# A two-layer graph attention kernel: the adjacency masks are transposed by DMA from SBUF to SBUF instead of on TensorE

## The chip, the core and the metric

The program runs on one core of one Trainium2 chip. The time is the device time of one execution in microseconds. The kernel before took 982.52, 982.70 and 984.24 us in three runs; the median is 982.7 us. One further execution was profiled.

## What is computed

The input is 16 graphs, each with 512 nodes of 256 features and a 0/1 adjacency matrix of 512x512. Every graph goes through one single-head attention layer (layer 0), a residual and a layer norm, then a four-head attention layer, an ELU, a one-head attention layer, a residual and a layer norm.

```python
# layer 0
Wh = h @ W;  s_i = Wh @ a1;  s_j = Wh @ a2
e = leaky(s_i[:, :, None] + s_j[:, None, :])
e = where(adj > 0, e, -9e15)
attention = softmax(e, axis=1)            # over the first node index
x = layernorm(x + leaky(attention @ Wh))
# layers 1 and 2
mask = (adj > 0) | eye(N)
e = leaky_relu(asrc[:, :, None, :] + adst[:, None, :, :])
e = where(mask, e, -1e9)
attn = softmax(e, axis=1)
out = einsum('bsdh,bshf->bdhf', attn, x @ W) + b
# layer 1: 4 heads, concat, elu; layer 2: 1 head
x = layernorm(x + layer2(elu(layer1(x))))
```

## The kernel before

The order of the work is written out by hand. One loop runs over steps t, and each engine has its own `step(t)` that lists what it does in that step for several graphs at once: layer 0 for graph t or t-1, the projection of layer 1 for t-2, the heads for t-3, layer 2 for t-4 and t-5. So a graph takes six steps, and from step 4 to step 15 every step holds work of every stage. Engines wait for one another on semaphores; each engine runs its own list strictly in order.

PSUM is a ring of eight banks (`Ring`). TensorE takes the next bank for each result, and before it writes it waits until the consumer of the bank's previous use, eight uses earlier, has freed it. `full_for` waits for a filled bank and `emptied` for a freed one.

The part that the change touches is the mask. `make_mask` (VectorE, L771) turns the int32 adjacency of a graph into a bf16 tile `mask` of 128x4x512, with 0 at an edge and -9e15 elsewhere. Layer 0 needs its transpose. `mask_rows` (TensorE, L216) transposes it as 16 blocks of 128x128 into two banks, `mask_T_low` (ScalarE, L565) copies one bank and `mask_T_high` (VectorE, L778) the other into `mask_T`. `masked0` (VectorE, L788) then adds `mask_T` to a row of scores in bank `s_row` and takes the maximum, four instructions and four accumulator reads. Its result feeds `shift_0` (ScalarE, L583), which `neg_shift_0` and `exp0` need. In ScalarE's list `shift_0` stands ahead of `expo(t - 4, LAST, 0)` and `expo(t - 4, LAST, 1)` (L657, L660), the exponentials of layer 2, and TensorE's `product2(t - 4, 0)` (L345) needs both. `self_mask` and `self_mask_T` on GpSimd clear the diagonals of both tiles for layers 1 and 2, a step later; `maxima` (L876) uses `mask_T` there.

SyncE issues all DMAs in one list: per step `load_x` (L414, waits until layer 0 of two graphs ago has used its `x_t` buffer), `load_adj` (L421, waits for the mask of the graph before, because there is one `adj_t` buffer) and `store` (L427).

Of the kernel before, what the change touches and what calls it, by code (L numbers as in the profile page):

```python
# [55 lines left out]
def build(nc, x, adj, w0, a0, w1, src1, dst1, b1, w2, src2, dst2, b2, out):  # L56
# [13 lines left out]
    STEPS = G + 5  # L70
# [4 lines left out]
    with ExitStack() as ctx:  # L75
# [7 lines left out]
        ident_b = sb("ident_b", [P, P], BF16)  # L83
# [60 lines left out]
        x_in, adj_in, out_stored = sem("x_in"), sem("adj_in"), sem("out_stored")  # L144
# [20 lines left out]
        POOL_CONSTS, THROUGH = 11, 2 * KF * H + 2 * KH  # L165
# [20 lines left out]
        def _(pe):  # L186
# [19 lines left out]

            def mask_rows(g, i):
                if not live(g):
                    return
                pe.wait_ge(mask_ready, nth(1, g, 0))  # L210
                u = take("maskT", g, i)
                rows = u.bank[:].bitcast(BF16).rearrange("p (b n) -> p b n", b=2)
                for j in range(2):
                    d = 2 * i + j
                    for b in range(NB):
# [133 lines left out]
            def step(t):  # L349
                product2(t - 5, 1)  # L350
# [6 lines left out]
                a_row(t - 3, 0)  # L357
                hid_rows(t - 4, 2)
                b_row(t - 3, 0)
                hid_rows(t - 4, 3)  # L360
                a_row(t - 3, 1)
                b_row(t - 3, 1)
                product2(t - 5, 3)
                a_row(t - 3, 2)
                wa0_rows(t)
                xl2_block(t - 4, 0)
                b_row(t - 3, 2)
                xl2_block(t - 4, 1)
                gather0(t - 1, 0)
                c_row(t - 3, 0)  # L370
                xl2_block(t - 4, 2)
                x1_rows(t - 2, 0)
                a_row(t - 3, 3)
                xl2_block(t - 4, 3)
                b_row(t - 3, 3)
                x1_rows(t - 2, 1)
                b_row(t - 4, LAST)
                c_row(t - 3, 1)
                a_row(t - 4, LAST)
                gather0(t - 1, 1)  # L380
                head(t - 3, 0, 0)
                c_row(t - 3, 2)
                head(t - 3, 0, 1)
                c_row(t - 3, 3)
                head(t - 3, 1, 0)
                xl1_half(t - 2, 0, 0)
                head(t - 3, 1, 1)
                mask_rows(t, 0)
                xl1_half(t - 2, 0, 1)
                mask_rows(t, 1)  # L390
                s_row(t)
                c_row(t - 4, LAST)
                xl1_half(t - 2, 1, 0)
                head(t - 3, 2, 0)
                hidden0(t - 1, 0)
                xl1_half(t - 2, 1, 1)
                hidden0(t - 1, 1)
                head(t - 3, 2, 1)
                xl1_half(t - 2, 2, 0)
                head(t - 3, 3, 0)  # L400
                product2(t - 4, 0)
                head(t - 3, 3, 1)
# [5 lines left out]
        def _(sp):  # L408
            def load_x(g):
# [4 lines left out]
                sp.dma_start(x_t[g % 2][:], x[g].rearrange("(b p) n -> p b n", p=P)).then_inc(x_in, 16)  # L414
# [143 lines left out]
        def _(act):  # L558
            def mask_T_low(g):
                if not live(g):  # L560
                    return
# [501 lines left out]
```

## Time and profile before

| | before |
|---|---|
| median of 3 runs | 982.7 us |
| profiled execution, its own time | 983.39 us |
| span of the profiled execution | 981.7 us |
| mean granted TensorE clock | 0.981 |
| busy: TensorE matmul / VectorE / ScalarE / GpSimd | 923.2 / 810.3 / 739.4 / 420.3 us |

The profiled execution is 0.7 us above the median of the runs, and 1.7 us of its own time lie outside the span. A busy share is an average over the filling of the pipeline, the twelve full steps and the draining. "[0.40 <-PE bank L274]" behind a row means that the engine sat idle for 0.40 us before this instruction and that a TensorE result of line 274 ended the wait. A DMA's landing is the time from its issue until its data is there.

### The profile page before, as it was taken

How to read it: one execution, taken by the hardware profiler on the slowest of the kernel's cores; microseconds unless marked ns; L12 is line 12 of the kernel's file. 1: busy time of each engine (PE TensorE's matmuls, PEld its weight loads, DVE VectorE, ACT ScalarE, POOL GpSimd, SP SyncE). 2: the span in 40 equal slices, each digit the busy share in tenths (PEclk: the TensorE clock that was granted, in tenths of full speed). 3: DMA queues.
4: the chain of work that ended last, by engine and by line, in shares of the span. 5: the costliest groups of instructions: out<-in, count | busy, mean ns of one | idle time of the engine just before them, and what ended most of it. 6: DMA issues, size and time to landing. Idle time of an engine off the chain costs nothing.

```text
span 981.7 us, 16706 instructions
## 1 busy us (share of the span) xinstructions
PE 923.2 (94%) x5824; PEld 790.1 (80%) x5824; DVE 810.3 (83%) x2200; ACT 739.4 (75%) x1441; POOL 420.3 (43%) x319
## 2 busy tenths in 40 slices
PE   1688999999999999999999999999999999999984
PEld 1356879888897988889798888979798897999863
DVE  4659797898989889898989989898998988697953
ACT  2449797879788787978878797887878798587842
POOL 1018072534618253451815345281635528181811
PEclk9789999999999999999999999999999999999996
DMA  7011201002020200202020020202002000000001
GB/s 241 6 59 65 65 2 65 1 2 86 1 86 2 68 19 1 87 1 86 2 86 2 1 87 1 87 1 86 2 1 86 2 22 1 22 2 22 2 22 44
DMA packets 28676, 37.38 MB, mean 38 GB/s; under 512 B 944, under 2 KB 20016, under 8 KB 28592
## 3 DMA queue, kind: packets, MB, share of 16 engines
q1 hardware_dynamic: 28592, 36.31, 11.4%
q8 instruction: 47, 0.77, 0.3%
q14 instruction: 37, 0.30, 0.1%
HBM read 27.92 MB, written 8.39 MB: 37 GB/s over the span
## 4 chain that ended last, share of the span: by engine, by line
PE 88%; DVE 5%; ACT 3%; issue 2%; POOL 1%; DMA 1%; SPq 0%; POOLq 0%; ACTq 0%; DVEq 0%
PE bank L311 22%; PE bank L196 12%; PE bank L334 11%; PE bank L274 11%; PE bank L233 11%; PE bank L345 10%; PE bank L247 5%; PE bank L323 3%; PE bank L216 2%; PE bank L258 1%; DVE junk L876 1%; DMA hid_T<-in_L_gnn_a_dram 1%; POOL logit L497 1%; DVE logit L888 1%; DVE attn L788 1%
## 5 line engine op out<-in xcount | busy, mean ns | idle before, releaser
L497 POOL TENSOR_TENSOR logit<-logit,mask 128x1024 f32<-128x1024 f32 x160 | 339.7, 2137 | 149.0 <-ACT logit L640 149.0
L311 PEld LDWEIGHTS bank<-xl,logit 128*128 128x128 f32 x2048 | 245.3, 192 | 12.4 <-issue 6.2
L311 PE MATMUL bank<-xl,logit 128*128 128x129 f32 x2048 | 249.1, 275 | 0.9 <-ACT logit L660 0.8
L640 ACT ACTIVATE logit<-bank,xl 128x512 f32<-128x512 f32 x320 | 197.1, 702 | 42.7 <-PE bank L196 42.7
L876 DVE CUSTOM_DVE_ANT_0 junk<-bank,mask_T 128x512 bf16<-128x512 f32 x320 | 200.8, 682 | 2.1 <-PE bank L196 2.1
L888 DVE TENSOR_TENSOR logit<-logit,bank 128x1024 f32<-128x1024 f32 x160 | 191.6, 1207 | 7.2 <-PE bank L196 4.4
L233 PE MATMUL bank<-attn,xs 128*128 128x512 f32 x256 | 119.3, 610 | 21.2 <-ACT xs L603 21.2
L274 PE MATMUL bank<-w_t,x1T 128*128 128x258 f32 (+1 forms) x512 | 134.4, 386 | 0.0
L345 PE MATMUL bank<-xl,logit 128*128 128x257 f32 x512 | 124.1, 387 | 4.0 <-ACT logit L660 4.0
L334 PE MATMUL bank<-w_t,hid_T 128*128 128x259 f32 x512 | 122.5, 382 | 0.0
L345 PEld LDWEIGHTS bank<-xl,logit 128*128 128x128 f32 x512 | 95.7, 194 | 16.7 <-ACT logit L660 4.5
L657 ACT ACTIVATE logit<-logit 128x1024 f32<-128x1024 f32 x80 | 84.6, 1058 | 31.8 <-DVE logit L888 31.5
L233 PEld LDWEIGHTS bank<-attn,xs 128*128 128x128 f32 x256 | 48.7, 196 | 71.6 <-issue 48.9
L669 ACT ACTIVATE hid<-bank,rden 128x128 f32<-128x128 f32 x256 | 77.1, 359 | 34.4 <-DVE rden L896 34.3
L334 PEld LDWEIGHTS bank<-w_t,hid_T 128*128 128x128 f32 x512 | 92.5, 190 | 11.7
L274 PEld LDWEIGHTS bank<-w_t,x1T 128*128 128x128 f32 x512 | 89.9, 190 | 10.2 <-issue 0.5
L196 PE MATMUL bank<-ident,xl 128*128 128x128 f32 x640 | 92.5, 273 | 2.3 <-DVE xl L857 1.7
L857 DVE TENSOR_TENSOR xl<-bank,bias_t 128x258 f32<-128x258 f32 (+1 forms) x128 | 53.0, 425 | 48.6 <-PE bank L274 48.6
L517 POOL TENSOR_TENSOR rstd<-var_eps,minus_half 128x4 f32<-128x4 f32 x16 | 16.3, 1017 | 179.6 <-DVE var_eps L941 179.6
L660 ACT ACTIVATE logit<-logit 128x1024 f32<-128x1024 f32 x80 | 84.5, 1056 | 3.4 <-DVE logit L888 3.3
L196 PEld LDWEIGHTS bank<-ident,xl 128*128 128x128 f32 x640 | 74.9, 136 | 10.4 <-DVE xl L857 2.5
L511 POOL TENSOR_TENSOR rstd<-var_eps,minus_half 128x4 f32<-128x4 f32 x16 | 16.1, 1009 | 154.0 <-DVE var_eps L832 154.0
(80 smaller groups left out, 1254.0 us busy)
## 6 DMA issues: line engine op xcount, KB each, us to landing
adj_t<-in_adj_dram SPq DMA_DIRECT2D x16, 1024.0 KB, 7.0
x_t<-in_x_dram SPq DMA_DIRECT2D x16, 512.0 KB, 3.8
out_dram<-out_t SPq DMA_DIRECT2D x16, 512.0 KB, 6.0
w_t<-in_L_gnn_W_dram SPq DMA_DIRECT2D x3, 256.0 KB, 7.0
w_t<-in_L_gnn_W_dram SPq DMA_DIRECT2D x1, 512.0 KB, 7.0
hid_T<-in_L_gnn_a_dram SPq DMA_DIRECT2D x1, 256.0 KB, 6.8
hid_T<-in_L_gnn_att_src_dram SPq DMA_DIRECT2D x1, 256.0 KB, 7.6
hid_T<-in_L_gnn_att_dst_dram SPq DMA_DIRECT2D x1, 256.0 KB, 7.3
```

The lines of the kernel that those rows point to most:

```text
L196: last = nc.tensor.transpose(u.bank[:, b * P:(b + 1) * P], cols[b].broadcast_to([P, P]), ident[:])
L233: last = nc.tensor.matmul(u.bank[:], xs[:, b, k * P:(k + 1) * P], attn0[g % 2][:, b, :], start=(b == 0), stop=(b == NB - 1))
L274: last = nc.tensor.matmul(u.bank[:, 0:n], x1T[:, k, q * P:(q + 1) * P], w1_t[:, k, cols], start=(k == 0), stop=(k == KF - 1))
L311: last = nc.tensor.matmul(u.bank[:, j * D1:(j + 1) * D1], logit[n][:, k, q * P:(q + 1) * P], xl1[g % 2][:, k, n * D1:(n + 1) * D1], start= ...
L334: last = nc.tensor.matmul(u.bank[:, 0:W2], hid_T[:, k, q * P:(q + 1) * P], w2_t[:, k, :], start=(k == 0), stop=(k == KH - 1))
L345: last = nc.tensor.matmul(u.bank[:, 0:F + 1], logit[LAST][:, k, q * P:(q + 1) * P], xl2[:, k, 2:], start=(k == 0), stop=(k == NB - 1))
L497: nc.gpsimd.tensor_tensor(logit[n][:, b, :], logit[n][:, b, :], mask[g % 4][:, b, :], ALU.add).then_inc(masked_ready[layer], 1)
L640: last = nc.scalar.activation(logit[n][:, b, :], u.bank[:], ACT.Prelu, bias=a_col(g, n, b), alpha=SLOPE)
L657: nc.scalar.activation(t, t, ACT.Exp)
L660: nc.scalar.activation(t, t, ACT.Exp).then_inc(exp_ready[of_head(n)], 1)
L876: last = nc.vector.tensor_tensor_reduce(junk[:, b, :], u.bank[:], mask_T[g % 4][:, b, :], 1.0, LOWEST, ALU.add, ALU.max, top[:, n, b:b + 1])
L888: nc.vector.tensor_tensor(t, t, row, ALU.subtract)\
```

## The change

The sixteen TensorE transposes per graph, the ScalarE copy and the VectorE copy go. SyncE issues four DMA transposes per graph instead, each from one 128x512 part of `mask` to a 128x4x128 part of `mask_T`; they are queued behind the load of the next graph's adjacency, which is now issued ahead of `load_x`. `masked0` and `self_mask` wait for the four DMAs to land. The bf16 identity is no longer built. The steps are renumbered on every engine.

```diff
-    STEPS = G + 5
+    STEPS = G + 6
...
-            def mask_rows(g, i):
-                ...
-                        last = nc.tensor.transpose(rows[:, j, b * P:(b + 1) * P],
-                                                   mask[g % 4][:, b, d * P:(d + 1) * P], ident_b[:])
-                last.then_inc(u.full, 1)
...
+            def turn_mask(g):
+                if not live(g):
+                    return
+                sp.wait_ge(mask_ready, nth(1, g, 0))
+                if g >= 4:
+                    ring.emptied(sp, "a_row", g - 4, LAST)
+                for b in range(NB):
+                    sp.dma_start_transpose(mask_T[g % 4][:, :, b * P:(b + 1) * P],
+                                           mask[g % 4][:, b, :]).then_inc(maskT_in, 16)
...
             load_x(1)
             load_adj(1)
+            turn_mask(0)
             for t in range(2, G + 6):
+                load_adj(t)
+                turn_mask(t - 1)
                 load_x(t)
-                load_adj(t)
                 store(t - 6)
...
             def self_mask(g):
-                ring.full_for(pool, "maskT", g, 1)
+                pool.wait_ge(maskT_in, nth(16 * NB, g, 16 * NB - 1))
...
-            def mask_T_low(g):
-                ...
-                nc.scalar.copy(mask_T[g % 4][:, 0:2, :],
-                               u.bank[:].bitcast(BF16).rearrange("p (b n) -> p b n", b=2)).then_inc(u.free, 1)
...
-            def mask_T_high(g):
-                ...
-                nc.vector.tensor_copy(mask_T[g % 4][:, 2:4, :],
-                                      u.bank[:].bitcast(BF16).rearrange("p (b n) -> p b n", b=2)).then_inc(u.free, 1)
...
             def masked0(g):
-                ring.emptied(dve, "maskT", g, 0)
-                ring.emptied(dve, "maskT", g, 1)
+                dve.wait_ge(maskT_in, nth(16 * NB, g, 16 * NB - 1))
...
             def step(t):
-                leaky(t - 3, 0, 0)
-                hid_cols(t - 4, 2)
+                leaky(t - 4, 0, 0)
+                hid_cols(t - 5, 2)
```

On TensorE, in a full step, the two groups of mask transposes stood in the middle of the heads and the projection. Before (L311 are the heads, L274 the projection of layer 1, L196 rows spread from single columns):

```order
L311 MATMUL bank<-xl_0,logit 128x129 x8
L216 MATMUL bank<-ident_b,mask 128x128 x8
L274 MATMUL bank<-w_t,x1T 128x266 x2
L216 MATMUL bank<-ident_b,mask 128x128 x8
L196 MATMUL bank<-ident,s 128x128 x4
L196 MATMUL bank<-ident,shift 128x128 x4
L274 MATMUL bank<-w_t,x1T 128x258 x2
```

The same place now, where the heads are L297, the projection L260 and the spread rows L195:

```order
L297 MATMUL bank<-xl_0,logit 128x129 x8
L260 MATMUL bank<-w_t,x1T 128x266 x2
L195 MATMUL bank<-ident,s 128x128 x4
L195 MATMUL bank<-ident,shift 128x128 x4
L260 MATMUL bank<-w_t,x1T 128x258 x2
```

The two L216 groups are gone and nothing else has moved. That holds for the whole program: on TensorE, VectorE, ScalarE and GpSimd the lists of before and of now are the same, instruction for instruction, once the mask transposes, the two copies and the identity's cast are struck out. The renumbering of the steps changes where a step begins, not the order.

On VectorE, the end of the stretch from `make_mask` to `masked0` in a full step stood like this before, with the semaphores that each row waits for (L888 subtracts the shift from the logits, L857 takes the projection out of PSUM):

```order
L888 TENSOR_TENSOR logit<-logit,bank 128x1024 [waits bank_full7,masked_ready1]
L857 TENSOR_TENSOR xl_1<-bank,bias_t 128x258 [waits bank_full1]
L857 TENSOR_TENSOR xl_1<-bank,bias_t 128x266 [waits bank_full4]
L778 COPY mask_T<-bank 128x1024 [waits bank_full5]
L857 TENSOR_TENSOR xl_1<-bank,bias_t 128x258 [waits bank_full0]
L888 TENSOR_TENSOR logit<-logit,bank 128x1024 [waits bank_full7,masked_ready2]
L788 ISA attn_1,top<-bank,mask_T 128x512 [waits bank_full6,bank_free5,bank_free3]
```

And now, where these are L865, L834 and, for `masked0`, L765:

```order
L865 TENSOR_TENSOR logit<-logit,bank 128x1024 [waits bank_full1,masked_ready1]
L834 TENSOR_TENSOR xl_1<-bank,bias_t 128x258 [waits bank_full3]
L834 TENSOR_TENSOR xl_1<-bank,bias_t 128x266 [waits bank_full5]
L834 TENSOR_TENSOR xl_1<-bank,bias_t 128x258 [waits bank_full0]
L865 TENSOR_TENSOR logit<-logit,bank 128x1024 [waits bank_full7,masked_ready2]
L765 ISA attn_1,top<-bank,mask_T 128x512 [waits bank_full6,maskT_in]
```

The copy is gone from the stretch, and `masked0` waits for the DMAs where it waited for two freed banks. On SyncE, the loads and the store of a full step and the next step's loads, before and then now:

```order
L414 DMA x_t<-in_x_dram 128x4x256 [waits bank_free2]
L421 DMA adj_t<-in_adj_dram 128x4x512 [waits mask_ready]
L427 DMA out_dram<-out_t 128x4x256 [waits out_ready]
L414 DMA x_t<-in_x_dram 128x4x256 [waits bank_free7]
L421 DMA adj_t<-in_adj_dram 128x4x512 [waits mask_ready]
```

```order
L415 DMA adj_t<-in_adj_dram 128x4x512 [waits mask_ready]
L407 DMA_TRANSPOSE mask_T<-mask 128x4x128 [waits bank_free1,mask_ready]
L407 DMA_TRANSPOSE mask_T<-mask 128x4x128 x3
L398 DMA x_t<-in_x_dram 128x4x256 [waits bank_free1]
L421 DMA out_dram<-out_t 128x4x256 [waits out_ready]
```

The adjacency load has moved ahead of the x load, so it goes out as soon as a mask is made, and the four transposes stand right behind it in the same queue.

## Rows read from the trace of the kernel before

**Rows 1.** The page: busy time by engine, and the chain that ended last.

```profile
PE 923.2 (94%) x5824; PEld 790.1 (80%) x5824; DVE 810.3 (83%) x2200; ACT 739.4 (75%) x1441; POOL 420.3 (43%) x319
...
PE 88%; DVE 5%; ACT 3%; issue 2%; POOL 1%; DMA 1%; SPq 0%; POOLq 0%; ACTq 0%; DVEq 0%
```

**Rows 2.** Busy time in one stretch: start:end, length, engines' busy us, clock, DMA.

```profile
390.00:410.00 20.00, 20.00 (x136) 18.41 (x135) 15.44 (x50) 18.49 (x38) 5.17 (x4) 1.00 0.33 106
```

**Rows 3.** Timeline of SyncE, full steps: start, duration, engine, line, operation.

```profile
393.60 0.37 SPq L414 DMA_DIRECT2D x_t<-in_x_dram  x1
394.01 0.51 SPq L421 DMA_DIRECT2D adj_t<-in_adj_dram  x1
...
450.55 0.37 SPq L414 DMA_DIRECT2D x_t<-in_x_dram  x1
```

**Rows 4.** Timeline of TensorE in a full step.

```profile
380.21 0.61 PE L216 MATMUL bank<-ident_b,mask 128*128 128x128 bf16 x8
380.66 1.11 PE L274 MATMUL bank<-w_t,x1T 128*128 128x266 f32 x4
381.61 0.61 PE L216 MATMUL bank<-ident_b,mask 128*128 128x128 bf16 x8
382.06 0.60 PE L196 MATMUL bank<-ident,s 128*128 128x128 f32 x4
...
394.51 1.90 PE L345 MATMUL bank<-xl,logit 128*128 128x257 f32 x8
```

**Rows 5.** Timeline of VectorE in the same step.

```profile
376.59 2.88 DVE L771 TENSOR_SCALAR mask<-adj_t 128x2048 bf16<-128x2048 int32 x1
...
383.06 0.68 DVE L778 COPY mask_T<-bank 128x1024 bf16<-128x1024 bf16 x1
384.14 0.43 DVE L857 TENSOR_TENSOR xl<-bank,bias_t 128x258 f32<-128x258 f32 x1 [0.40 <-PE bank L274]
...
385.61 0.68 DVE L788 CUSTOM_DVE_ANT_0 attn<-bank,mask_T 128x512 f32<-128x512 f32 x1
...
388.05 0.08 DVE L788 DVE_READ_ACCUMULATOR2_ANT top<- 128x1 f32 x1
```

**Rows 6.** Timeline of ScalarE in the same step.

```profile
380.91 1.01 ACT L565 COPY mask_T<-bank 128x1024 bf16<-128x1024 bf16 x1
...
388.17 0.85 ACT L583 ACTIVATE shift<-top,s 128x1 f32<-128x1 f32 x4
...
390.88 1.04 ACT L660 ACTIVATE logit<-logit 128x1024 f32<-128x1024 f32 x1
```

**Rows 7.** DMA issues near 16, 114, 166 and 850 us: KB, us to landing.

```profile
adj_t<-in_adj_dram SPq DMA_DIRECT2D x1, 1024.0 KB, 5.8
...
adj_t<-in_adj_dram SPq DMA_DIRECT2D x1, 1024.0 KB, 6.8
...
adj_t<-in_adj_dram SPq DMA_DIRECT2D x1, 1024.0 KB, 6.1
...
out_dram<-out_t SPq DMA_DIRECT2D x1, 512.0 KB, 2.9
```

**Rows 8.** Timeline of VectorE while the pipeline fills, graphs 0, 1 and 2.

```profile
14.82 1.22 DVE L771 TENSOR_SCALAR mask<-adj_t 128x2048 bf16<-128x2048 int32 x1
...
19.02 0.69 DVE L788 CUSTOM_DVE_ANT_0 attn<-bank,mask_T 128x512 f32<-128x512 f32 x1 [0.30 <-PE bank L196]
...
31.54 1.22 DVE L771 TENSOR_SCALAR mask<-adj_t 128x2048 bf16<-128x2048 int32 x1
...
40.43 0.69 DVE L808 COPY gath<-bank 128x512 f32<-128x512 f32 x1 [7.68 <-PE bank L233]
...
42.15 0.69 DVE L788 CUSTOM_DVE_ANT_0 attn<-bank,mask_T 128x512 f32<-128x512 f32 x1
...
60.13 1.22 DVE L771 TENSOR_SCALAR mask<-adj_t 128x2048 bf16<-128x2048 int32 x1
...
67.33 0.68 DVE L788 CUSTOM_DVE_ANT_0 attn<-bank,mask_T 128x512 f32<-128x512 f32 x1
```

More of the change, by code:

```diff
@@ new lines, in step @@
+                leaky(t - 4, 2, 1)
+                expo(t - 4, 0, 0)
+                gathered0(t - 2)
+                x1_cols(t - 3)
+                shifts(t - 4, 2)
+                expo(t - 4, 0, 1)
+                leaky(t - 4, 3, 0)
+                leaky(t - 5, LAST, 0)
+                leaky(t - 4, 3, 1)
+                expo(t - 4, 1, 0)
+                shifts(t - 4, 3)
+                expo(t - 4, 1, 1)
+                leaky(t - 5, LAST, 1)
+                shifts(t - 5, LAST)
+                take_head(t - 4, 0, 0)
@@ new lines, in step @@
+                expo(t - 4, 2, 0)
+                take_head(t - 4, 0, 1)
+                expo(t - 4, 2, 1)
+                take_head(t - 4, 1, 0)
+                expo(t - 4, 3, 0)
+                expo(t - 4, 3, 1)
+                take_head(t - 4, 1, 1)
+                mix0(t - 2, 0)
+                shift_0(t - 1)
+                expo(t - 5, LAST, 0)
+                take_head(t - 4, 2, 0)
+                mix0(t - 2, 1)
+                expo(t - 5, LAST, 1)
+                exp_hidden(t - 4, 0)
@@ L973, in step @@
             def step(t):
+                xl1_out(t - 4, 3, 1)
+                elu(t - 5, 1)
+                denominators2(t - 6, 2)
+                summed2(t - 6, 2)
+                maxima(t - 4, 0)
+                hid_cols(t - 5, 3)
+                rden_0(t - 2)
+                maxima(t - 4, 1)
+                denominators2(t - 6, 3)
+                center(t - 3)
+                summed2(t - 6, 3)
+                maxima(t - 4, 2)
+                dot_x(t - 1)
+                xl2_out(t - 5, 0)
+                shifted(t - 4, 0, 0)
+                xl2_out(t - 5, 1)
+                shifted(t - 4, 0, 1)
+                xl2_out(t - 5, 2)
+                xl2_out(t - 5, 3)
+                maxima(t - 4, 3)
+                shifted(t - 4, 1, 0)
+                shifted(t - 4, 1, 1)
+                x1_cols(t - 3)
+                maxima(t - 5, LAST)
+                denominators(t - 4, 0, 0)
+                shifted(t - 4, 2, 0)
+                denominators(t - 4, 0, 1)
+                shifted(t - 4, 2, 1)
+                make_mask(t - 1)
+                gathered0(t - 2)
+                denominators(t - 4, 1, 0)
+                shifted(t - 4, 3, 0)
+                denominators(t - 4, 1, 1)
+                shifted(t - 4, 3, 1)
+                xl1_out(t - 3, 0, 0)
+                xl1_out(t - 3, 0, 1)
+                xl1_out(t - 3, 1, 0)
+                shifted(t - 5, LAST, 0)
+                masked0(t - 1)
+                denominators(t - 4, 2, 0)
+                shifted(t - 5, LAST, 1)
+                neg_shift_0(t - 1)
+                if t == 1:
+                    through_weights()
+                spreads2(t - 6)
+                summed0(t - 2, 0)
+                denominators(t - 4, 2, 1)
+                center2(t - 6)
+                xl1_out(t - 3, 1, 1)
+                summed0(t - 2, 1)
+                elu(t - 4, 0)
+                xl1_out(t - 3, 2, 0)
+                denominators(t - 4, 3, 0)
+                spreads(t - 2)
                 denominators2(t - 5, 0)
```

267 lines of the change are left out of this document (81 added, 186 removed).

## The prediction

> **What bounds the kernel now.** I read the page first: TensorE's matmuls are busy for 923.2 of 981.7 us and make 88% of the chain that ended last [rows 1]. A share over the whole span mixes filling, full steps and draining, so I went on to the busy time of single stretches. Between 390 and 410 us TensorE is busy for 20.00 of 20.00 us, VectorE for 15.44, ScalarE for 18.49 and GpSimd for 5.17 [rows 2]. In a full step TensorE is the bound and has no gap. A full step is as long as the distance of two x loads of SyncE, 450.55 − 393.60 = 56.95 us [rows 3]. The timelines of one such step, engine by engine, then show what hangs on the transposed mask and how early it must be there [rows 4 to 6]. The start of the program is another matter: there the engines wait for one another in turn, and each late mask is seen [rows 8].
>
> **What goes.** On TensorE, the first group of eight mask transposes holds the engine from 380.21 to 380.66, where the next matmul starts, and the second from 381.61 to 382.06 [rows 4]: 2 × 0.45 = 0.90 us a graph; I count 0.88, since neighbouring matmuls overlap at their ends. Graphs 4 to 15 are handled in full steps without gaps, so this is worth 12 × 0.88 = 10.6 us. On VectorE a copy of 0.68 us goes [rows 5], on ScalarE one of 1.01 us [rows 6]. Both engines have free time in a full step (4.6 and 1.5 us in the 20 us above), so these give nothing by themselves, but they let VectorE reach `masked0` earlier. The freed banks cost nothing: with two uses less per step, each bank that TensorE takes was last used longer ago. The identity's cast on GpSimd lies in the idle start.
>
> **What is added: a wait, and how long it is.** The order on the four compute engines is otherwise the same, so the question is one number, L: the time from the end of `make_mask` to the landing of the fourth DMA transpose. Ahead of the transposes in SyncE's queue now stands the adjacency load of 1 MB, released by the same mask. Together 1.5 MB go through the queue. The trace shows no DMA transpose, but it shows 1.5 MB: an x load of 0.5 MB, 0.41 us later [rows 3] an adjacency load of 1 MB that lands 6.1 or 6.8 us after its issue in two steps in which no store runs beside it [rows 7]. From the first issue to the last landing that is 6.5 and 7.2 us. If a transposing DMA moves its bytes as a copy does, L is between these; I take 7.0, nearer to the longer because there are four issues of about 0.4 to 0.5 us (0.37 and 0.51 in [rows 3]) in place of one. From below L can't be under the adjacency load alone, which landed in 5.8 us [rows 7], if the queue keeps its order. From above, four transposes of which each starts when the one before has landed, at the smallest issue-to-landing time of any 0.5 MB transfer here, 2.9 us [rows 7], end at 5.8 + 4 × 2.9 = 17.4 us. I keep both ends and take the row that has the same bytes in the same queue.
>
> The Trainium skill's "DMA: Bandwidth & Descriptors", section "Latency and other measured facts", gives 261 GB/s as the effective bandwidth of a transposing DMA. By it the 0.5 MB would take about 2.0 us of data time, an estimate from that page; L would be some 0.6 us longer and the sum 1.2 us higher. No run of before shows it.
>
> **When L hurts in a full step.** `make_mask` ends at 376.59 + 2.88 = 379.47 [rows 5]. Without the copy and with TensorE 0.88 earlier, VectorE reaches `masked0` at about 385.61 − 0.68 − 0.20 = 384.7, 5.2 us after the mask (half of the 0.40 us of idle time in front of L857 goes too). At L = 7.0 it waits some 1.8 us. Behind `masked0` on VectorE stand the reciprocals and the shift of layer 2's logits, on ScalarE `shift_0` and, behind it in the list, the last exponentials of layer 2. Who waits for them is TensorE's `product2(t - 4, 0)`, which starts at 394.51 now [rows 4] and at 393.63 with the transposes gone. From the end of `masked0`, 388.05 + 0.08 = 388.13 [rows 5], to the end of the last exponential, 390.88 + 1.04 = 391.92 [rows 6], there are 3.79 us, and `masked0` itself takes 388.13 − 385.61 = 2.52. So the transposes must land by 393.63 − 3.79 − 2.52 = 387.32, or 7.85 us after the mask. Up to there the wait is hidden by work that TensorE has queued anyway (heads, layer 0's product, projection). Beyond it, TensorE stands still for L − 7.85 in each full step. Without this cover the 1.8 us would cost 22 us.
>
> The other waits are far from late. `self_mask` on GpSimd, which now waits for the DMAs, stands a step later in its list. The x load stands behind the transposes in SyncE's list, but it waits for layer 0's result (393.60 [rows 3]), 14 us after the mask, and the queue is empty by then. The store behind it keeps its place.
>
> **When L hurts at the start.** The first mask is ready at 14.82 + 1.22 = 16.04, and `masked0` started at 19.02 [rows 8]. Loads of weights are still in flight there, so I add 0.4: the transposes land at 16.04 + 7.4 = 23.4, which is 4.4 us late, and all that follows on VectorE waits behind it. For graph 1 the mask is ready at 32.76 and the transposes land 7.0 us later, but VectorE first waits for layer 0's gather (40.43 + 0.69 = 41.12), so they are hidden there, and since the TensorE transposes between are gone, `masked0` follows 1.0 us sooner than at 42.15: 3.4 us late. For graph 2 the mask is ready at 61.35 + 3.4 = 64.75 and lands at 71.75, against 67.33: 4.4 us late. From graph 3 on, TensorE is busy enough to hide it. The start costs 4.4 us, and I claim nothing for the transposes of graph 3.
>
> **The sum.** 983.4 (the profiled execution's own time) − 10.6 + 4.4 = 977.2 us. The median of the runs lies 0.7 us below that execution, so the forecast is 976.5 us. With other L the start costs 2L − 9.6 (it is met in graphs 0 and 2), and full steps 12 × (L − 7.85) beyond 7.85: L = 6.5 gives 975.5, 7.85 gives 978.2, 8.15 gives 982.4 (no change), 10 gives 1008, 11.5 gives 1029 and 17.4 gives 1112.
>
> **Rivals.** First, on the other side: the four transposes go one after another, each with a trip of its own, or move their bytes at less than half of a copy's rate, so that L passes 8.3. The place is `masked0`; it holds up ScalarE's `shift_0`, and through the exponentials behind it `product2`; each further microsecond costs 14 us. For it: four DMAs share one semaphore and `masked0` waits for the last; a single 0.5 MB transfer has 2.9 us of trip though its data needs about half of that; and nothing in the trace shows that a transpose runs at a copy's rate. Against: copies issued back to back overlap their trips, as the x load and the adjacency load do, and four issues of 0.5 us are over when the adjacency is still moving. If each transpose adds 1 us of its own, L is 10 to 11 and the time 1008 to 1022.
>
> The Trainium skill's "VectorE: DVE Perf Modes", section "The three transpose paths", speaks against the change: it gives 1309 ns for a 128x128 bf16 block through the DMA crossbar and 390 ns through TensorE. If 16 blocks paid that in series, L would be above 20 us, an estimate from that page, and the time beyond 1150 us; the trace has TensorE at 0.90 us for all 16, so that page's figures are not a rate there, and I count them as one trip.
>
> Second, no change: L falls between 8.0 and 8.3, or the 0.88 us is hidden in part because VectorE and ScalarE, busy for 77 and 92% of that stretch [rows 2], take over as the bound. Then only the start's 4 us and a part of the gain remain: 980 to 986 us. Third, the DMA does better than a copy in the queue, L is 5.8, and the time is 974.
>
> **How the numbers follow.** L up to 8.0: 0.49, 973 to 980 us. No change: 0.12 (0.01 of it still on the faster side). One transpose after another: 0.39, of which 0.25 lie up to L = 11.5 (1029 us) and 0.14 beyond. About 2 us, 0.2%, is what a measurement of this kernel can tell from no change. Faster 0.50, same 0.11, slower 0.39. The range for 8 in 10 reaches from 972 to 1030 us, which leaves out the 0.14 and a little below; the likeliest case alone has 973 to 980.
>
> **What would show it.** Right: transposes of a graph land 6.5 to 7.8 us after `make_mask` ends; `masked0` has an idle time of 1 to 2.5 us in full steps whose releaser is the DMA; x loads 56.1 us apart; TensorE without gaps; `masked0` of graph 0 at about 23.4 us. Wrong: idle time of TensorE in front of `product2` with a ScalarE exponential as its releaser, x loads 57 us apart or more, or issues of the transposes on SyncE that take over 1 us each.

## The result, and the profile after

| | before | after |
|---|---|---|
| median of 4 runs each, same chip | 983.14 us | 993.15 us |
| profiled execution, its own time | 983.39 us | 991.5 us |
| span | 981.7 us | 989.8 us |
| busy: TensorE / VectorE / ScalarE | 923.2 / 810.3 / 739.4 us | 915.6 / 806.2 / 724.2 us |

The changed kernel is slower: ratio 1.0098, 95% interval 1.0081 to 1.0116. 976.5 us was forecast, faster at 0.50 and slower at 0.39. The time lies within 972 to 1030 us, but on the other side of no change. The accounts below are of the profiled execution, the fastest of the four: they explain the 8.1 us between the spans, of the 10.0 us between the medians.

The page of the changed kernel: busy time, the chain that ended last by engine, `masked0`'s group (busy time, mean ns | idle time before it), and the transposes (count, median us from issue to landing).

```profile
PE 915.6 (93%) x5568; PEld 778.8 (79%) x5568; DVE 806.2 (81%) x2184; ACT 724.2 (73%) x1425; POOL 420.1 (42%) x318
...
PE 71%; DVE 9%; ACT 6%; DMA 5%; SPq 4%; issue 4%; POOL 1%; POOLq 0%; ACTq 0%; DVEq 0%
...
L765 DVE CUSTOM_DVE_ANT_0 attn<-bank,mask_T 128x512 f32<-128x512 f32 x64 | 40.4, 687 | 55.6 <-DMA mask_T<-mask 55.6
...
mask_T<-mask SPq DMA_TRANSPOSE x64, 5.1
```

Every engine is busy for less time than before, and the program is longer. The chain tells why: TensorE held 88% of it [rows 1] and holds 71% now, and 9% belong to the DMAs and to SyncE's queue, which had 1% before. VectorE stands still for 55.6 us in front of `masked0`, each time for the DMA.

SyncE in a full step (graph 7), start and duration; `x4` are four issues in a row:

```profile
334.32 0.37 SPq L415 DMA_DIRECT2D adj_t<-in_adj_dram  x1
334.79 5.17 SPq L407 DMA_TRANSPOSE mask_T<-mask  x4
349.96 0.37 SPq L398 DMA_DIRECT2D x_t<-in_x_dram  x1
...
406.39 0.37 SPq L398 DMA_DIRECT2D x_t<-in_x_dram  x1
```

The line of the transposes, all graphs (smallest, median, largest ns on SyncE), and DMA traffic from the mask of graph 7 to its `masked0`:

```profile
L407 SPq DMA_TRANSPOSE mask_T<-mask x64: 1188/1272/2116, 16.5 to 792.8; - x64
...
DMA to landing us min/median/max: 2.4/5.1/7.6
```

```profile
DMA packets 2704, 1.57 MB, mean 179 GB/s; under 512 B 2192, under 2 KB 2192, under 8 KB 2704
...
adj_t<-in_adj_dram SPq DMA_DIRECT2D x1, 1024.0 KB, 5.6
mask_T<-mask SPq DMA_TRANSPOSE x4, 4.5
```

An issue of a transpose takes 1.27 us of SyncE, against 0.37 us for a load. The adjacency load of 1 MB lands 5.6 us after its issue. The four transposes, by their issue and landing records, land 6.17, 6.67, 7.18 and 7.64 us after the mask of graph 7: after the load, and then 0.50 us apart for 128 KB each, or 262 GB/s. So L, from the end of `make_mask` to the last landing, is 7.64 us in a graph with no other traffic beside the transposes.

The same stretch of VectorE and, for graph 6, which is one of the late ones, VectorE, ScalarE and TensorE:

```profile
331.42 2.87 DVE L756 TENSOR_SCALAR mask<-adj_t 128x2048 bf16<-128x2048 int32 x1
...
341.96 0.69 DVE L765 CUSTOM_DVE_ANT_0 attn<-bank,mask_T 128x512 f32<-128x512 f32 x1 [2.51 <-DMA mask_T<-mask]
```

```profile
285.81 0.69 DVE L765 CUSTOM_DVE_ANT_0 attn<-bank,mask_T 128x512 f32<-128x512 f32 x1 [5.08 <-DMA mask_T<-mask]
...
288.26 0.08 DVE L765 DVE_READ_ACCUMULATOR2_ANT top<- 128x1 f32 x1
```

```profile
288.38 0.85 ACT L569 ACTIVATE shift<-top,s 128x1 f32<-128x1 f32 x4 [5.11 <-DVE top L765]
...
291.10 1.04 ACT L646 ACTIVATE logit<-logit 128x1024 f32<-128x1024 f32 x1
```

```profile
285.11 1.95 PE L297 MATMUL bank<-xl,logit 128*128 128x129 f32 x16
288.40 1.14 PE L260 MATMUL bank<-w_t,x1T 128*128 128x258 f32 x4 [1.34 <-DVE top L765]
289.69 2.02 PE L297 MATMUL bank<-xl,logit 128*128 128x129 f32 x16 [0.15 <-DVE logit L865]
292.19 2.00 PE L331 MATMUL bank<-xl,logit 128*128 128x257 f32 x8 [0.48 <-ACT logit L646]
```

This is the path that the prediction named [rows 4 to 6]: DMA, `masked0`, `shift_0`, the last exponential of layer 2, `product2` (L331). From the end of `masked0` (288.34) to the end of the exponential (292.14) it takes 3.80 us, against 3.79 in the prediction. A second wait on the way was not in it: TensorE's projection (L260) wants the bank `s_row`, which `masked0` frees only when it has read it. It comes earlier on the same path, so it shifts the idle time and doesn't add to it. The three waits shown make 1.97 us, but this step is 2.85 us longer than an undisturbed one of 55.88 us (below): the other 0.88 us stand as busy time of TensorE (56.76 us in this step), since the ends of matmuls are modelled in the profile.

DMA traffic of graph 6 between its mask and its `masked0`:

```profile
q1 hardware_dynamic: 2704, 1.57, 80.0%
q8 instruction: 1, 0.02, 0.6%
q14 instruction: 1, 0.01, 0.2%
```

Beside the same 2704 packets of data there are two more, from the queues that fetch instructions: by the packet records one of 8 KB, 0.36 us long, and one of 16 KB, 1.10 us long. In graph 7 there are none. Over the whole trace, seven graphs (2, 4, 5, 6, 10, 11, 14) have such a packet that starts 5.4 us or more after the mask, while the transposes move, and their L is 8.9 to 10.2 us. Graphs 0, 1, 3, 7, 8, 9, 12 and 13 have none in that time, and their L is 7.6 to 7.9 us (graph 15 has no adjacency load ahead).

**One formula for all steps.** The table has L and the length of the step, from one `make_mask` to the next, for graphs 4 to 14 of the changed kernel and of three of the experiments told below (before: 56.95 us [rows 3]).

```
graph                    4     5     6     7     8     9    10    11    12    13    14
after          L      9.41  8.99 10.22  7.64  7.91  7.79  9.92  9.04  7.69  7.59  8.93
               step  57.82 57.50 58.73 56.15 56.43 56.30 58.44 57.55 56.21 56.10 57.44
e1_swap        L      7.20  7.30  8.08  6.38  6.37  6.39  7.40  7.60  6.37  6.37  6.47
               step  55.88 55.88 56.59 55.87 55.88 55.88 55.92 56.11 55.88 55.87 55.88
e2_late        L      9.33  8.96 10.07  7.67  7.66  8.18  9.94  9.00  7.62  7.66  8.54
               step  56.60 56.23 57.35 55.88 55.88 55.87 57.21 56.28 55.88 55.88 55.88
e3_one         L      9.44  9.14 10.21  7.68  8.01  8.14 10.15  9.28  7.98  7.74  9.61
               step  57.85 57.65 58.72 56.18 56.52 56.64 58.66 57.79 56.48 56.24 58.12
```

A step is 55.88 us, and L − 7.37 longer where L is above 7.37 (8.61 in e2_late, where `masked0` is used later); these three numbers, read off the table, fit each of its 44 steps within 0.1 us, and the eleven steps of e10_warm as well, from which none was read. So the transposes' going is worth 56.95 − 55.88 = 1.07 us a step, and an L of up to 7.37 us costs nothing. In the changed kernel the eleven steps gain 11 × 1.07 = 11.8 and lose 14.1 (the sum of L − 7.37), of which 10.9 are what the six late graphs among them have above 7.6 us. By the starts of `make_mask` the eleven steps are 2.27 us longer than before.

**The start.** VectorE while the pipeline fills, to be read against [rows 8]:

```profile
23.94 0.69 DVE L765 CUSTOM_DVE_ANT_0 attn<-bank,mask_T 128x512 f32<-128x512 f32 x1 [7.89 <-DMA mask_T<-mask]
...
65.38 1.22 DVE L756 TENSOR_SCALAR mask<-adj_t 128x2048 bf16<-128x2048 int32 x1
...
76.10 0.69 DVE L765 CUSTOM_DVE_ANT_0 attn<-bank,mask_T 128x512 f32<-128x512 f32 x1 [4.39 <-DMA mask_T<-mask]
```

TensorE there, before and now, and its clock now (last but two column: granted clock):

```profile
53.49 5.12 PE L233 MATMUL bank<-attn,xs 128*128 128x512 f32 x8 [7.87 <-ACT xs L603]
...
75.97 2.40 PE L196 MATMUL bank<-ident,xl 128*128 128x128 f32 x20 [1.14 <-DVE xl L857]
```

```profile
57.17 6.69 PE L219 MATMUL bank<-attn,xs 128*128 128x512 f32 x8 [7.61 <-ACT xs L589]
...
84.59 4.53 PE L195 MATMUL bank<-ident,xl 128*128 128x128 f32 x20 [4.74 <-DVE xl L834]
```

```profile
56.00:62.00 6.00, 4.83 (x6) 2.19 (x7) 2.70 (x16) 3.08 (x7) 0.00 (x0) 0.50 0.00 1
...
84.00:90.00 6.00, 5.41 (x26) 5.42 (x27) 4.68 (x16) 4.84 (x12) 3.73 (x3) 0.50 0.07 23
```

`masked0` of graph 0 is 4.9 us late, of graph 1 3.2 us, of graph 2 8.8 us (L = 9.48, a late one) and of graph 3 11.1 us. Two waits of TensorE end in stretches with a granted clock of 0.50 (1.2 GHz). Twenty matmuls take 4.53 us there behind a wait of 4.74 us, and took 2.40 us before behind 1.14. Eight matmuls take 6.69 us behind 7.61 us, and took 5.12 us before behind 7.87; but these are not the change's doing, for in e6_before_order below, which has no DMA transpose, they took 6.62 us behind the same 7.87. By the start of graph 4's mask the program is 8.57 us late. From the last `make_mask` to the end it makes up 2.73 us: 8.57 + 2.27 − 2.73 = 8.1 us, the difference of the spans.

### The profile page after: what moved, and what is told of

Read it like the earlier page. It is cut to its first block, busy times and chain, and to the rows that moved or that the text cites. A ratio compares the mean times of both kernels' runs of the same rounds, so it can differ in the third digit from the quotient of the medians.

```text
span 989.8 us, 16195 instructions
## 1 busy us (share of the span) xinstructions
PE 915.6 (93%) x5568; PEld 778.8 (79%) x5568; DVE 806.2 (81%) x2184; ACT 724.2 (73%) x1425; POOL 420.1 (42%) x318
## 4 chain that ended last, share of the span: by engine, by line
PE 71%; DVE 9%; ACT 6%; DMA 5%; SPq 4%; issue 4%; POOL 1%; POOLq 0%; ACTq 0%; DVEq 0%
PE bank L297 14%; PE bank L320 11%; PE bank L219 11%; PE bank L331 10%; PE bank L195 10%; PE bank L260 7%; DMA mask_T<-mask 5%; SPq L407 4%; PE bank L309 3%; DVE mask L756 3%; PE bank L233 2%; DVE attn L765 2%; PE bank L244 1%; ACT logit L646 1%; ACT logit L643 1%
## 5 line engine op out<-in xcount | busy, mean ns | idle before, releaser
L297 PEld LDWEIGHTS bank<-xl,logit 128*128 128x128 f32 x2048 | 244.8, 192 | 15.2 <-issue 9.4
L297 PE MATMUL bank<-xl,logit 128*128 128x129 f32 x2048 | 249.6, 275 | 1.8 <-DVE logit L865 0.9
L865 DVE TENSOR_TENSOR logit<-logit,bank 128x1024 f32<-128x1024 f32 x160 | 191.4, 1206 | 5.2 <-PE bank L195 3.4
L219 PE MATMUL bank<-attn,xs 128*128 128x512 f32 x256 | 120.1, 614 | 26.3 <-ACT xs L589 26.3
L260 PE MATMUL bank<-w_t,x1T 128*128 128x258 f32 (+1 forms) x512 | 135.6, 388 | 3.7 <-DVE top L765 3.5
L331 PE MATMUL bank<-xl,logit 128*128 128x257 f32 x512 | 124.0, 386 | 7.0 <-ACT logit L646 7.0
L331 PEld LDWEIGHTS bank<-xl,logit 128*128 128x128 f32 x512 | 94.8, 192 | 21.1 <-ACT logit L646 9.0
L260 PEld LDWEIGHTS bank<-w_t,x1T 128*128 128x128 f32 x512 | 89.8, 190 | 16.6 <-DVE top L765 5.3
L195 PE MATMUL bank<-ident,xl 128*128 128x128 f32 x640 | 95.0, 278 | 5.9 <-DVE xl L834 5.3
L195 PEld LDWEIGHTS bank<-ident,xl 128*128 128x128 f32 x640 | 77.2, 140 | 14.0 <-DVE xl L834 6.1
L765 DVE CUSTOM_DVE_ANT_0 attn<-bank,mask_T 128x512 f32<-128x512 f32 x64 | 40.4, 687 | 55.6 <-DMA mask_T<-mask 55.6
```

The source lines that it names most:

```text
L195: last = nc.tensor.transpose(u.bank[:, b * P:(b + 1) * P], cols[b].broadcast_to([P, P]), ident[:])
L219: last = nc.tensor.matmul(u.bank[:], xs[:, b, k * P:(k + 1) * P], attn0[g % 2][:, b, :], start=(b == 0), stop=(b == NB - 1))
L260: last = nc.tensor.matmul(u.bank[:, 0:n], x1T[:, k, q * P:(q + 1) * P], w1_t[:, k, cols], start=(k == 0), stop=(k == KF - 1))
L297: last = nc.tensor.matmul(u.bank[:, j * D1:(j + 1) * D1], logit[n][:, k, q * P:(q + 1) * P], xl1[g % 2][:, k, n * D1:(n + 1) * D1], start= ...
L331: last = nc.tensor.matmul(u.bank[:, 0:F + 1], logit[LAST][:, k, q * P:(q + 1) * P], xl2[:, k, 2:], start=(k == 0), stop=(k == NB - 1))
L865: nc.vector.tensor_tensor(t, t, row, ALU.subtract)\
```

## The experiments

The theory after the traces: what counts is L alone; L is 7.6 us because the transposes queue behind 1 MB of adjacency and then move at 128 KB in 0.50 us, and more where an instruction fetch falls among them. Rivals: the issues on SyncE set L; the DMA traffic slows the engines; it is the wait's place, not its length. A ratio below is to runs of the kernel before on the same chip, with its 95% interval.

### e1_swap: the transposes ahead of the adjacency load

```diff
-            load_adj(1)
             turn_mask(0)
+            load_adj(1)
             for t in range(2, G + 6):
-                load_adj(t)
                 turn_mask(t - 1)
+                load_adj(t)
                 load_x(t)
```

> Transposes issued ahead of the next adjacency load. Theory (the time is set by the landing of the fourth transpose, L after the mask; the changed kernel has L of 7.6 us because the 1 MB load drains first, and 8.9 to 10.2 us where an instruction fetch falls into the transposes): L becomes four issues of 1.27 us and about 1.2 us of landing, some 6.3 us, and 7.5 to 8.2 with a fetch, nearly all under the 7.85 us that a full step hides; full steps give back about 9 us, the start 2 to 3 us: 980 to 983 us. Rival 1 (the 1.27 us issues on SyncE alone set L, the load ahead is harmless): L stays at 7.6, 992 to 994 us. Rival 2 (the DMA traffic itself slows the engines): 993 us as well.

Measured: 975.31 us (974.09 to 976.05), ratio 0.9911 [0.9896, 0.9926]. SyncE and `masked0` in the step of graph 7, whose mask ends at 323.91:

```profile
323.94 5.12 SPq L407 DMA_TRANSPOSE mask_T<-mask  x4
329.11 0.58 SPq L415 DMA_DIRECT2D adj_t<-in_adj_dram  x1
```

```profile
330.32 0.69 DVE L765 CUSTOM_DVE_ANT_0 attn<-bank,mask_T 128x512 f32<-128x512 f32 x1 [1.25 <-DMA mask_T<-mask]
```

The transposes land 2.44, 3.76, 5.05 and 6.38 us after the mask, 1.3 us apart. Ahead of the load it is the issues of 1.27 us that pace them, where behind it the load and their data did. L = 6.4 lies below 7.37, the wait of 1.25 us is free, and the forecast's gain is there, and larger. The same transposes and the same traffic with another order: the order was the loss, and traffic that slows the engines falls as a rival. The time is below the 980 to 983 us that were expected.

### e2_late: masked0 used later

VectorE runs `masked0` after `shifted(t - 5, LAST, 1)`, and ScalarE `shift_0` behind both exponentials of layer 2:

```diff
-                masked0(t - 1)
                 denominators(t - 4, 2, 0)
                 shifted(t - 5, LAST, 1)
-                neg_shift_0(t - 1)
+                masked0(t - 1)
...
                 spreads(t - 2)
+                neg_shift_0(t - 1)
...
-                shift_0(t - 1)
                 expo(t - 5, LAST, 0)
...
+                shift_0(t - 1)
                 leaky0(t - 1)
```

> The DMAs as in the changed kernel; masked0 stands behind the last shift of layer 2 on VectorE, shift_0 behind the last exponential of layer 2 on ScalarE. Theory (the late mask reaches TensorE through shift_0, the exponentials behind it and product2): product2 no longer hangs on the mask; only the bank of the score row does, until L of about 9.0 us; the 9.5 us lost in full steps shrink to about 3: 985 to 988 us. Rival (the loss in full steps is not this path, but banks or engines slowed by the transfers): 992 to 994 us.

Measured: 985.15 us (984.33 to 986.71), ratio 1.0018 [1.0008, 1.0027]. L is as in the changed kernel (table), but undisturbed steps take 55.88 us, and late ones L − 8.61 more. So the price hangs on who stands behind the wait: with the exponentials out of it the limit moves by 1.24 us. The waits of TensorE's matmuls (us in total, times, longest) show what is late next:

```profile
PE bank L219 <- ACT xs L589: 32.7, 3, 23.2
...
PE bank L331 <- ACT logit L646: 4.0, 2, 3.6
...
PE bank L260 <- DVE top L765: 2.7, 3, 1.2
```

In the full steps it is the projection with its bank `s_row`, no longer `product2` (its 4.0 us are nearly all at the program's end). The start is worse, graph 4's mask 11.75 us late instead of 8.57: TensorE waits 32.7 us for layer 0's scaled features there, and 26.3 in the changed kernel. How much of that is the edit's is open, since graph 0's transposes landed 2.4 us later in this execution (L = 10.28 instead of 7.87).

### e4_lone, e4b_lone_off and e13_two_rows: packets of another queue among the transposes

A load of one row of 8,156 bytes from ScalarE's queue into a tile that nobody reads, timed to fall among the transposes (e4_lone), far from them (e4b_lone_off), or two such rows among them (e13_two_rows):

```diff
+            def lone_row(g):
+                ...
+                act.dma_start(lone[:], adj[g].rearrange("(a b) n -> a (b n)", a=1)[:, 0:LONE]).then_inc(lone_in, 16)
```

> The changed kernel, and in each step ScalarE's queue loads one row of 8 KB that lies on one DMA engine, issued about 4 us after the mask so that it falls among the transposes. Theory (a transpose moves in step over all 16 DMA engines, so a packet that holds one of them holds all): every graph's transposes land 1.3 us or more later than 7.6 us, L of 9 us or more in nearly all graphs; about 8 graphs lose 1 to 1.5 us more: 1000 to 1005 us. Rival (the fetches in the late graphs are chance; 8 KB is 0.3 us of one engine of 16): 993 to 995 us, L as before.

> The same 8 KB row, issued later in the step, where no transpose is under way: the control for the load itself. Both theories: 992 to 995 us, the L of the changed kernel.

> Changed kernel, with two row loads of 8,156 bytes (to two partitions) instead of one from ScalarE's queue, at the place where one delayed the last transpose from 7.58 to 7.9 us. Theory (the transposes run in step on all 16 DMA engines, so each waits for the busiest): if both rows go to the same engine, the last transpose of graphs without an instruction fetch lands 0.6 to 0.75 us later than without rows (8.2 to 8.35 us after the mask); if to two engines at the same time, 0.3 to 0.4 us later (7.9 to 8.0). Rival (any packet among the transposes costs a fixed 1.3 us or more once it is long enough, as the 16 KB instruction fetches do): 8.9 us or more in every graph.

Measured: 994.38 us (ratio 1.0107), 992.36 us (1.0085) and 999.2 us (one run). The traffic of graph 7 in e13_two_rows, where q10 is ScalarE's queue (each row counts a second packet of 4 bytes):

```profile
q1 hardware_dynamic: 2704, 1.57, 80.9%
q10 hardware_dynamic: 4, 0.02, 0.6%
```

```
L of graphs without a fetch      3     7    12    13   mean
after                         7.59  7.64  7.69  7.59   7.63
e4b_lone_off                  7.58  7.56  7.59  7.60   7.58
e4_lone                       7.88  7.88  7.93  7.96   7.91
e13_two_rows                  8.16  8.12  8.21  8.19   8.17
```

One row is a packet of 0.34 us and delays the last landing by 0.28 us; two rows, whose packets follow one another, take 0.67 us and delay it by 0.54 us; far from the transposes a row does nothing. So a single packet among the transposes delays the last of them by about the packet's own length, as if they moved in step and waited for the engine that is behind; which engine carries what, the records don't tell. The expectation of e4_lone, 1.3 us or more for a row, was wrong. The fetches cost more than that: packets of 0.3 to 1.1 us and delays of 1.3 to 2.6 us. The same seven graphs are late and have a fetch in e4b_lone_off and in e3_one below (there graph 9 too, with a packet at 5.42 us and L = 8.14). Without a fetch between mask and landing only graph 0 is ever so late, while the weights load (L = 9.50 in e4b_lone_off). A fetch at the head of the adjacency load does it too: at 0.06 us in graph 2 of e4_lone and at 0.49 us in graph 10 of e5_early, the load lands 7.4 and 7.9 us after the mask instead of 5.6, and L is 9.4 and 9.9 us.

That the fetch is the cause, two things show. In e10_warm (below) the fetches fall in other graphs, and the late landings went with them. And the packet records show the transposes standing: in graph 5 of the changed kernel the 16 KB packet runs from 5.84 to 6.99 us after the mask; 27 packets of the transposes (256 B or less, which mostly take 18 ns) start between 6.41 and 6.55 us, take 1.3 to 1.45 us each and end together at 7.84 to 7.90 us. The first landing, at 6.12 us, is on time, the second comes at 8.00 us instead of 6.6. Why the standstill begins half a microsecond into the fetch and outlasts it is open.

### e3_one and e3_one_swap: one DMA for the whole mask

The four transposes of a graph become one, behind the adjacency load (e3_one) or ahead of it (e3_one_swap). `mask_T` is laid out as 128x4x4x128, and `masked0` and `maxima` read four pieces of 128.

```diff
-                for b in range(NB):
-                    sp.dma_start_transpose(mask_T[g % 4][:, :, b * P:(b + 1) * P],
-                                           mask[g % 4][:, b, :]).then_inc(maskT_in, 16)
+                sp.dma_start_transpose(mask_T[g % 4][:].rearrange("p b d j -> p (b d) j"),
+                                       mask[g % 4][:].rearrange("p b n -> p (b n)")).then_inc(maskT_in, 16)
```

> Transposes ahead of the adjacency load, and the whole mask in one DMA transpose instead of four (masked0 and maxima read the other block order). If the 1.27 us of an issue are a fixed cost of each DMA, the one issue takes 1.3 to 2 us and L falls from 6.4 to about 4.5 us, below the 5.2 us that VectorE needs anyway: the idle time in front of masked0 goes in full steps, the start gains 2 us twice, 971 to 973 us. If an issue costs by the block, the one issue takes some 5 us, L stays at 6.4 and the time at 974 to 976 us.

> Changed kernel, with the four transposes of a graph issued as one DMA that transposes all of the mask, still queued behind the load of the next graph's adjacency. Theory (the queue: the transposes start when the 1 MB adjacency load has drained, about 5.6 us after the mask, and then need 0.5 us per 128 KB, so the last lands at about 7.6 us whatever their issues cost): the one DMA issues sooner (about 2 us instead of 5.2) and yet lands 7.4 to 7.8 us after the mask where no instruction fetch falls among it; masked0 still waits 2.3 to 2.9 us in those graphs, late graphs stay late, and the whole takes 988 to 993 us. Rival (the number of DMAs or their issues on SyncE set the landing): it lands by 5 us, as the one DMA ahead of the adjacency load did, and the whole takes 970 to 975 us.

Measured: e3_one_swap 969.91 us (968.73 to 970.7), ratio 0.9859 [0.9843, 0.9876]; e3_one 994.69 us (994.07 to 996.42), ratio 1.0119 [1.0104, 1.0134]. SyncE in the step of graph 7, ahead of the load and behind it, and `masked0` of the first:

```profile
319.28 1.90 SPq L406 DMA_TRANSPOSE mask_T<-mask  x1
321.22 1.00 SPq L414 DMA_DIRECT2D adj_t<-in_adj_dram  x1
```

```profile
335.04 0.37 SPq L414 DMA_DIRECT2D adj_t<-in_adj_dram  x1
335.51 5.16 SPq L406 DMA_TRANSPOSE mask_T<-mask  x1
```

```profile
316.38 2.87 DVE L755 TENSOR_SCALAR mask<-adj_t 128x2048 bf16<-128x2048 int32 x1
...
324.32 0.68 DVE L767 CUSTOM_DVE_ANT_1 attn<-bank,mask_T 128x512 f32<-128x512 f32 x1
```

Ahead of the load the one DMA is issued in 1.9 us, lands 4.27 us after the mask (4.3 to 5.5 in all full steps), and `masked0` waits for nothing (0.34 us in graph 4, the one with 5.5). So an issue has a fixed cost: one for all the bytes takes 1.9 us, four take 5.1. Behind the load the same DMA lands after 7.68 us, as the last of the four did: there neither the count of DMAs nor their issues matter, as the theory had it; the time is a little above the 988 to 993 us expected. Its issue was not the expected 2 us but 5.16, as long as the four; it ends when the load has nearly drained, so SyncE seems to be held by the queue ahead. That reading is from one pair of kernels.

### e5_early and e12_one_swap_early: the mask half a step earlier

With five buffers of `mask` and `mask_T`, `make_mask(t)` stands behind `spreads(t - 2)` instead of `make_mask(t - 1)` at the step's head. e5_early has the changed kernel's DMAs in their order, e12_one_swap_early the one DMA ahead of the load.

```diff
-                make_mask(t - 1)
...
                 spreads(t - 2)
+                make_mask(t)
```

> The changed kernel's DMAs in its order, but make_mask stands half a step earlier on VectorE (behind spreads, where GpSimd is idle) and there are five buffers for each mask. Theory (only the landing relative to masked0 counts): no idle time in front of masked0 after graph 0 however late a transpose lands, make_mask takes 1.2 us in place of 2.9, full steps of 55.9 us, the first mask is made ahead of the dot products: 968 to 975 us. Rival (the DMA transposes slow the engines or TensorE by their traffic): full steps stay above 56.9 us, 985 us or more.

> One DMA transpose of the whole mask, issued ahead of the adjacency load, and the mask itself made half a step earlier into five buffers: the two edits that were fastest apart (969.9 and 973.7 us). Theory: in the full steps TensorE waits for nothing with the first edit already, so the second can give only what it gave in the period (x loads 55.71 apart against 55.88, 12 x 0.17 = 2 us) and something in the first four graphs: 965 to 969 us. Rival (the two hide the same wait, and the rest is TensorE's own work): 969 to 971 us, within 0.2% of the first edit alone.

Measured: e5_early 973.72 us (973.24 to 974.35), ratio 0.9901 [0.9886, 0.9916]; e12_one_swap_early 970.32 us (969.83 to 970.94), ratio 0.9867 [0.985, 0.9883]. In e5_early L is 7.5 to 9.9 us in the full steps, with fetches as before though in other graphs, and from graph 5 on every step takes 55.71 us: with the mask 43 us ahead of its use the slow transposes are free. Together the two edits are no better than the one DMA ahead of the load alone: the steps are 0.17 us shorter, and about 2 us are lost again at the start, where `masked0` of graph 3 comes at 106.97 us instead of 105.13. The two hide the same wait, as the rival had it.

### e6_before_order: the loads' order without the transposes

The kernel before, with `load_adj` ahead of `load_x` in each step, as the changed kernel has it.

```diff
-                load_x(t)
                 load_adj(t)
+                load_x(t)
                 store(t - 6)
```

> The kernel before with one part of the change alone: load_adj ahead of load_x in SyncE's list. Theory (the order of the loads matters only for the transposes behind it): 982 to 984 us, no change. Rival (the earlier adjacency load itself costs or gives time): more than 2 us from 983.

Measured: 983.35 us (982.5 to 984.13), ratio 0.9998 [0.9988, 1.0007]. The loads' order by itself does nothing.

### e10_warm: TensorE kept busy at the start

The changed kernel with 36 transposes, whose result nobody reads, in each of two long waits of TensorE.

```diff
+                if g == 1 and k == 0:
+                    for _ in range(36):
+                        nc.tensor.transpose(u.bank[:, 0:P], ident[:], ident[:])
...
+                u = take("a_row", g, n) if g == 0 and n == 0 else None
+                if u:
+                    for _ in range(36):
+                        nc.tensor.transpose(u.bank[:, 0:P], ident[:], ident[:])
```

> The changed kernel with 36 needless 128x128 transposes in each of the two long waits of TensorE in the start (ahead of layer 0's gather of graph 1 and of the first score rows of graph 0), written to a bank that is then overwritten. Theory (the start costs 9 us where I forecast 4.4 because the longer waits let the clock fall to 1.2 GHz for longer): the gather takes 3.6 us in place of 6.7 and the rows 2.4 in place of 4.5, the time falls by 3 to 5 us to 988 to 990. Rival (only the late masks count at the start): 993 us.

Measured: 993.68 us (993.31 to 996.33), ratio 1.0109, no lower than the changed kernel.

```profile
51.75 4.09 PE L218 MATMUL bank<-ident 128*128 128x128 f32 x36
59.53 6.74 PE L222 MATMUL bank<-attn,xs 128*128 128x512 f32 x8 [3.68 <-ACT xs L596]
...
81.38 4.09 PE L273 MATMUL bank<-ident 128*128 128x128 f32 x36
85.46 2.40 PE L195 MATMUL bank<-ident,xl 128*128 128x128 f32 x20
```

The first 36 ended 3.68 us too soon: the clock fell all the same and the eight matmuls took 6.74 us. The second 36 did their work: no idle time, and the twenty matmuls took 2.40 us instead of 4.53. From the start of graph 2's `masked0` to that of graph 3's mask it is 30.49 us here and 31.37 in the changed kernel, so on this path the clock behind the second wait cost some 0.9 us.

The time doesn't show it, for the added instructions also moved the fetches. L in this execution, and the start of the first fetch at 5.4 us or later, in us after the mask:

```
graph                    4     5     6     7     8     9    10    11    12    13    14
after          L      9.41  8.99 10.22  7.64  7.91  7.79  9.92  9.04  7.69  7.59  8.93
               fetch  6.38  5.84  5.62                    5.43  6.46              5.60
e10_warm       L      9.29  7.69  8.71  8.88  9.00  9.23  8.61  7.63  9.71  9.06 10.66
               fetch  7.13        5.70  5.88  5.97  6.71  5.43        5.81  5.89  5.74
```

Graphs 5 and 11 have lost their fetch and are on time; graphs 7, 8, 9, 12 and 13 have one now and are late. So the lateness belongs to the fetch and not to the graph, and the eleven steps lose 17.4 us here, 3.3 more than in the changed kernel. Graph 0's transposes landed 2.3 us later than there (L = 10.18 instead of 7.87), graph 2's, without a fetch, 1.5 us sooner (7.94 instead of 9.48), and graph 3's mask comes at the same time, 107.46 and 107.47 us.

## Why the prediction was wrong, point by point

The step that failed is the size of L: "I take 7.0, nearer to the longer because there are four issues of about 0.4 to 0.5 us". It was 7.6 us undisturbed and 8.9 to 10.2 us in seven of sixteen graphs.

- **The queue.** A transposing DMA doesn't move its bytes as fast as a copy: behind the load it takes 0.50 us for 128 KB, 2.0 us for the graph, or 262 GB/s, where the loads of the kernel before moved 369 and 381 GB/s in the two microseconds from 396 us on. The prediction took its 1.5 MB from two loads, which need 6.5 to 7.2 us together [rows 3, 7]. The rate of 261 GB/s that the Trainium skill's "DMA: Bandwidth & Descriptors", section "Latency and other measured facts", gives (for a middle dimension that is not contiguous) was weighed and put aside; the trace agrees with it, with its 262 GB/s, and L = 7.6 is what it would have given. The issues, mis-sized threefold (1.27 us, not 0.4 to 0.5), didn't matter behind the load (e3_one), only ahead of it (e1_swap).
- **What else is in the queues.** That instruction fetches fall among the transposes was in no term. The six late graphs of the full steps, all with a fetch, cost 10.9 us, as much as the whole gain that was forecast. The first rival had the right sign, place and path, with the limit of 8.3 us, but not this cause.
- **The cover.** The transposes had to land by 7.37 us after the mask, not by 7.85. About 0.2 of the 0.48 us is TensorE's coming sooner than 0.88 us, and 0.1 that `product2`'s weight load stands 0.11 us ahead of its first matmul, on which the limit was reckoned; the rest is open. The form, free up to a limit and one for one beyond it, held in all kernels.
- **The gain.** 0.88 us a step was 1.07, since the matmuls beside the transposes also started sooner than their edges let one read (from the heads' start to the next group's 1.94 us before, 380.21 − 378.27, and 1.85 in e3_one_swap).
- **The start.** 4.4 us was 8.57. That L "is met in graphs 0 and 2" was right for the waits, but graph 2's had two terms too small. Its transposes landed 9.48 us after the mask instead of 7.0, with a fetch among them: 2.5 us. And its mask came 5.25 us late (65.38 − 60.13) instead of 3.4, 1.57 us of that because the eight matmuls ahead took 6.69 us instead of 5.12, which the change doesn't cause. Behind that the lateness stays as it is, 8.8 us at graph 2's `masked0` and 8.57 at graph 4's mask: graph 3's wait of 2.60 us lengthens its step by 0.14 us (49.90 against 49.76 in e3_one_swap, where it doesn't wait), so "From graph 3 on, TensorE is busy enough to hide it" held. With L at 4.3 to 4.7 (e3_one_swap) the start costs nothing: graph 4's mask comes at 148.74 us, and at 148.81 before.
- **The sum.** Forecast −10.6 + 4.4 = −6.2 us; measured on the span +8.1. Of the 14.3 us between, 4.2 are the start and 10.1 the steps: 14.06 lost to L beyond the limit (10.9 of it in the late graphs), less 3.94 because gain and ending gave 14.5 instead of 10.56. That the ending gave 2.73 us where a step's gain is 1.07 isn't explained; it differs between executions (1.46 in e3_one_swap, 1.19 in e10_warm).
- **Right:** TensorE's bound, the path through the exponential to `product2` with its 3.79 us, the free hiding up to a limit, and the sign that it named for being wrong: idle time in front of `product2` released by ScalarE, issues over 1 us.

What the change meant to do is worth 13.6 us when the transposes are ahead of the load and in one DMA: 969.91 us is the fastest of all (e12_one_swap_early is equal to it).

## What to carry to other kernels

Work that is moved from an engine to a DMA gets a deadline: work it out from the trace as "free up to here, one for one beyond", and then ask what is queued ahead in the same queue and what else the same DMA engines do in that time. Put the transfer that somebody waits for ahead of the one that has a whole step of time, and make it one DMA where the count of issues paces it. A margin under the deadline that is smaller than the disturbances (here 0.85 us were forecast, against 1.3 to 2.6 us) is none.

## What the runs showed of the hardware

- Issuing a DMA transpose from SBUF to SBUF takes 1.27 us of SyncE for 128x512 bf16 and 1.9 us for 128x2048; a plain load of 0.5 MB takes 0.37 us.
- Alone in the queue, the first of four transposes lands 2.44 us after the mask and the one DMA of 512 KB 4.3 us; behind 1 MB of loads the data follows at 0.50 us per 128 KB.
- A packet of 0.34 us from another queue delays the landing of a transpose by 0.28 us, two by 0.54 us; instruction fetches of 8 to 16 KB in that time delay it by 1.3 to 2.6 us, and where they fall changes with the program's instructions (e10_warm).
- `make_mask` took 2.87 us in the full steps of the changed kernel and 1.23 us half a step earlier (e5_early), the same instruction on the same data.
